# Order of VectorE's two portions in each piece of a fused attention and deformable-sampling loop

### What does this kernel compute?

```python
x = x + _L0_conv_ref(_ln_c(x), ...)            # windowless attention, 8 heads, 1024 tokens
t = _to_tokens(x)
t = t + _L0_ffn_ref(_ln_t(t), ...)             # 8 dense experts
x = _from_tokens(t, x)
x = x + _L1_conv_ref(_ln_c(x), ...)            # deformable: 3x3, 5x5, 7x7 taps

# inside the deformable convolution, for every tap k and pixel:
y0 = jnp.floor(py); x0 = jnp.floor(px)
wy = (py - y0)[:, None]; wx = (px - x0)[:, None]
sampled = v00 * (1 - wy) * (1 - wx) + v01 * (1 - wy) * wx + v10 * wy * (1 - wx) + v11 * wy * wx
return jnp.einsum('bckhw,ck->bchw', sampled, wflat)
```

### What was edited?

In each piece of the loop VectorE's weighting of the gathered patches is moved ahead of its portion of attention or experts, and of the gated sum `finish` of the first image that stands at the first piece of the last visit. `prepare` stays last. The other engines' programs, the first two images ahead of the loop and the `finish` of the second image behind its last piece are as they were.

```diff
                 for slot in range(slots):
                     which, q = divmod(slot, IMAGE_SLOTS)
+                    p, v, u = place_in_pair(slot)
+                    here[slot % BUFFERS] += 16 * sizes[slot]
+                    combine(step, v, pair, u, slot, here[slot % BUFFERS])
                     if q == 0:
                         pre = Chain(pre_steps, dve, 2 * pair + 2 + which)
                     before(pre, q, 2 * pair + 2 + which)
                     if q == IMAGE_SLOTS - 1:
                         pre.end()
-                    p, v, u = place_in_pair(slot)
                     if u == 0 and p == len(visits) - 1:
                         finish(step, 0, pair)
-                    here[slot % BUFFERS] += 16 * sizes[slot]
-                    combine(step, v, pair, u, slot, here[slot % BUFFERS])
                     if u == v.conv.prepare_at:
                         prepare(step, *next_visit(p, pair))
                 finish(step, 1, pair)
```

### What does the profiler show before the change?

The page is one execution under the profiler, slowest core; times in us unless marked ns, Lnnn a source line. Parts: engine busy times, 40 slices in busy tenths (PEclk is TensorE's granted clock), DMA queues, the critical chain, the costliest instruction groups (busy, mean ns, idle before and its releaser), DMA issues. The chain is left out here.

```text
span 18544.5 us, 188107 instructions
## 1 busy us (share of the span) xinstructions
PE 13684.8 (74%) x59492; PEld 8420.2 (45%) x59492; DVE 12216.1 (66%) x14819; ACT 4799.3 (26%) x7494; POOL 10355.8 (56%) x10838
## 2 busy tenths in 40 slices
PE   5787767776777677777667776777677757888877
PEld 3455444543544354445444544544354424444432
DVE  2235775677467756765775577467756777888885
ACT  2422222222222222222222222222222223222235
POOL 0037776777677777777776777677767751000012
PEclk9877776777687677767776777677667768998988
DMA  1012332233223222322332233223322320000000
GB/s 37 19 27 68 84 93 58 69 88 89 54 73 92 77 59 75 95 65 65 81 95 58 69 86 90 54 73 91 84 55 77 91 66 6 0 0 0 0 5 16
DMA packets 791787, 1106.77 MB, mean 60 GB/s; under 512 B 479936, under 2 KB 587553, under 8 KB 789997
## 3 DMA queue, kind: packets, MB, share of 16 engines
q0 software_dynamic: 440320, 864.71, 17.7%
q1 hardware_dynamic: 350536, 230.80, 5.4%
HBM read 1047.77 MB, written 49.00 MB: 59 GB/s over the span
## 5 line engine op out<-in xcount | busy, mean ns | idle before, releaser
L1153 POOL DMA_INDIRECT def_patches<-def2a_table,def_index x3136 | 2989.1, 953 | 1139.4 <-issue 925.9
L1153 POOL DMA_INDIRECT def_patches<-def2b_table,def_index x3136 | 2974.8, 949 | 1004.5 <-issue 938.9
L1799 DVE TENSOR_TENSOR def_patches<-def_patches,def_sums_ps 128x1344 f32<-128x1344 f32 (+3 forms) x1408 | 1975.2, 1403 | 2358.0 <-DMA def_patches<-def1b_table,def_index 756.6
L1295 PE MATMUL pre_ps<-pre_work,attn_value 128*32 128x128 f32 x18432 | 3263.3, 336 | 0.0
L1801 DVE TENSOR_REDUCE def_sums_ps<-def_patches 128x336 f32<-128x1344 f32 (+3 forms) x1408 | 3094.7, 2198 | 48.6
L1295 PEld LDWEIGHTS pre_ps<-pre_work,attn_value 128*32 128x32 f32 x18432 | 2273.4, 135 | 780.5 <-issue 563.6
L1540 ACT ACTIVATE pre_work<-pre_ps 128x512 f32<-128x512 f32 x2304 | 1375.6, 597 | 4335.0 <-PE pre_ps L1285 4312.1
L1285 PE MATMUL pre_ps<-ident,pre_work 128*128 128x128 f32 x9216 | 2033.7, 360 | 557.0 <-ACT pre_work L1533 528.8
L1459 PE MATMUL def_wide_ps<-def_off_w,def_image 128*128 128x98 f32 (+4 forms) x12640 | 2301.8, 318 | 3.6 <-ACT def_image L1593 3.6
L1272 PE MATMUL pre_ps<-attn_turned 64*128 64x512 bf16 x2304 | 867.8, 464 | 1832.8 <-DVE attn_low L1706 1598.2
L1706 DVE CUSTOM_DVE_ANT_0 pre_logits<-pre_ps,attn_bias 128x1024 f32<-128x1024 f32 x1152 | 1410.6, 1224 | 1189.1 <-PE pre_ps L1272 749.2
(11 more groups left out here) (314 smaller groups left out, 14255.3 us busy)
## 6 DMA issues: line engine op xcount, KB each, us to landing
attn_bias<-bias_windows SPq DMA_DIRECT2D x576, 240.0 KB
def_patches<-def2a_table,def_index POOLq DMA_INDIRECT x3136
def_patches<-def2b_table,def_index POOLq DMA_INDIRECT x3136
def_patches<-def1a_table,def_index POOLq DMA_INDIRECT x1600
def_patches<-def1b_table,def_index POOLq DMA_INDIRECT x1600
def_patches<-def0a_table,def_index POOLq DMA_INDIRECT x576
def_patches<-def0b_table,def_index POOLq DMA_INDIRECT x576
def_stage<-mid_normed SPq DMA_DIRECT2D x34, 256.0 KB
```

Source lines behind the costliest of these rows:

```text
L1153: nc.gpsimd.indirect_dma_start(patches[:, n % BUFFERS, (t - first) * s.patch:(t - first + 1) * s.patch], None, v.table[:], bass.IndirectOf ...
L1295: last = nc.tensor.matmul(back[lane:lane + LANE, t * P:t * P + P], value[:, at, h, :], probs_t[:, i % 2, at * P:at * P + P], start=(at == ...
L1799: step.then(v_.tensor_tensor(corners, corners, over(shares, one), ALU.mult))
```

### What were the times without the change?

| what | value |
|---|---|
| median of 3 runs | 18567.21 us (18561.45 to 18573.39) |
| the profiled execution | 18547.02 us, span 18544.5 us, granted clock 0.764 |
| TensorE matmul busy | 13684.8 us (74%) |
| VectorE busy | 12216.1 us (66%) |
| ScalarE busy | 4799.3 us (26%) |
| GpSimd busy | 10355.8 us (56%) |
| GpSimd busy, 8000 to 10000 us | 1433.37 of 2000 us |
| TensorE, VectorE busy, 8000 to 10000 us | 1434.61 and 1315.49 of 2000 us |

### Faster or slower?

New time over old: 1.0084, so slower.

The changed kernel took 18726.33 us (18718.68 to 18736.12, 4 runs) where the kernel before took 18570.3 us (18561.45 to 18582.5, 4 runs): ratio 1.0084, 95% interval 1.0066 to 1.0101. It is slower by 156 us.

The account below looks back on a forecast made before the run. The prediction took GpSimd to bound the loop over image pairs. Delays of 3 us at a pair's end and 5 us after the second 3x3 indices gave 64 us over eight pairs: 18,630 us, range 18,530 to 18,740.

Parts of the forecast that it names:

- GpSimd bounds the loop, and what can change is its waiting, mostly for the indices of the next sampling: Loop over image pairs: 10,624 gathers need some 13,200 us on GpSimd; only its waits, mostly for next sampling's indices, can change.
- The attention falls one piece later against the gathers: VectorE's loop: weighting and attention still alternate; the delay is paid where GpSimd waits for a chain starting from the attention part.
- 3 us per pair where a pair ends: End of a pair: normalization stands between the last weighting, which waits for its gather, and the gated sum; 3 us more.
- 5 us per pair in the second 3x3 visit: Attention part follows a waiting weighting, about 10 us later; TensorE's convolution for 5x5 indices moves, 5 us reach GpSimd.
- The sum, 64 us: Whole loop: the pair-end and second 3x3 delays make 8 us per pair, 64 us over eight pairs.
- The other way: Earlier freed buffers halve GpSimd's 275.2 us of waits for VectorE's sums, TensorE's slack hides delays: about 18,430 us; faster 0.18.

### Why was the prediction right in its direction and short in its size?

The main cause, as the runs showed it: two waits, each about half of the loss of 156 to 171 us. Moving the weighting ahead of the attention portion does not cost VectorE any work; it puts the attention portion, and all that TensorE and ScalarE do after it, one weighting later against the gathers. In most of the 1,408 pieces (176 in each pair of images) that costs nothing. In two places it does. A visit is here one kernel size for one image of a pair: two visits each of 3x3, 5x5 and 7x7 taps, with 8, 24 and 56 pieces.

- In the 3x3 visits TensorE is nearly full, and its convolution makes the indices that GpSimd waits for next. VectorE's attention portions now stand behind weightings that wait up to 8.4 us for gathers; TensorE waited 6.8 us for them in a visit where it had not waited for them at all, and that visit took 114.34 us instead of 105.35, at the same granted clock of 0.69. With the new order in the eight pieces of the second 3x3 visit alone the kernel took 52 us more than before.
- The preparation of the next visit's positions stays last in its piece, and needs a convolution that TensorE makes after its attention portion of the piece before. TensorE had two weightings and an attention portion of VectorE's time for that and has one weighting and an attention portion now, so VectorE waits 4 to 8 us in the second 5x5 and again in the first 7x7 visit of each pair, where it had not waited. It then comes late to the gated sum of the first image five pieces on (in the pair shown 42.3 us after the second 7x7 visit's first gather, 34.4 with the preparation one piece later), and GpSimd waits for buffers: 9.8 to 15.6 us in each of the second 7x7 visits, 14 on average, where it had waited 4.1 to 8.9. With the preparation one piece later the changed kernel took 18642.95 us instead of 18732.51, 89.6 us less, and the second 7x7 visits were as long as before. The two waits of the preparation were taken away together; the loss shows only behind the second of them. The later preparation was not run with the old order everywhere, where the preparation hardly waits in these visits (0.31 us once), so a gain of its own there is not ruled out.

With both taken away (new order in the 5x5 and 7x7 visits only, preparation later) it took another 87.6 us less, 18555.40 us against 18561.78 before, ratio 0.9994 (0.9984 to 1.0004). What each cause is worth depends on the other, though: with the old order in the 3x3 visits the later preparation was worth about 60 us and not 90 (53 us over the kernel before became 6 under it). The new order in the first 3x3 visit has no run of its own.

Point by point:

- *GpSimd bounds the loop, and what can change is its waiting, mostly for the indices of the next sampling.* The first half is borne out: busy times of all engines stayed within 0.4%, and GpSimd's waits for VectorE's indices went from 244.9 to 412.6 us within the loop. "Mostly" was a misreading: within the loop GpSimd waited more for buffers (423 us in the two large rows, 275.2 and 147.9) than for indices, as 1178.6 of the 1423.5 us for indices lie ahead of the loop. The buffer rows fell to 383 us in all, but in the second 7x7 visits the waits for buffers grew, and the prediction did not look there.
- *The attention falls one piece later against the gathers; this is paid only where a chain from the attention ends in a wait of GpSimd.* Borne out: the 5x5 visits lost 8 us in all, and the new order in eight pieces of 176 alone made a third of the loss. The waits that the prediction listed were not all of them: the preparation also ends in a wait of GpSimd.
- *3 us per pair where a pair ends, because the normalization now stands behind the last weighting.* Borne out: the first 3x3 visit, which holds that moment, grew by 20.7 us over the seven pairs behind the first, 3.0 each on average. With the old order in the 3x3 visits this growth stayed.
- *5 us per pair in the second 3x3 visit.* The mechanism was right and the size short: 59.7 us over the same seven pairs, 8.5 each. The delay of the attention portion was as forecast (10.1 us in the pair shown), but TensorE had less work in hand than was assumed: 6.8 us of it became waiting and the visit 9.0 us longer.
- *The sum, 64 us.* This is the step that failed; measured were 156 us, within the range but at its upper edge. The range held because it was wide, not because the sum had the terms: about half of the loss came from one that is not in it. The term left out is the preparation. The prediction followed what VectorE hands to TensorE and not what TensorE has to hand back: `prepare` has no line in the diff, but the time between the attention portion that starts TensorE and the preparation that needs it shrank by one weighting. That was worth 90 us. Also left out was the loop's start: there the first weighting waits 11.89 us for the first gather, and the normalization that opens the pair starts 15.6 us after that gather instead of 0.8; 12.7 us in the first 3x3 visit, once.
- *The other way, buffers freed earlier shorten GpSimd's waits.* The row named for it, 275.2 us, did not halve but grew to 298.0. Buffers did come free earlier in the first 3x3 visit (some 21 us of waiting became 11 to 13), and that was worth nothing, since the next indices were not there any sooner: the wait for them, 11 to 17 us before, became 22 to 25.

One more cause was thinkable: that VectorE and GpSimd disturb each other more in the new order, so that gathers take longer. GpSimd was busy 10,355.8 us before, 10,392.5 and 10,383.8 us in two traces of the changed kernel, and 10,386.0 us in the kernel that was as fast as before, so this does not explain the loss. The Trainium skill (SBUF — State Buffer, section "SBUF: two separate sides") says that VectorE in a two-port mode shuts GpSimd out from writing descriptors; no run here shows it, and these busy times do not need it.

Open stays why the first 7x7 visits became shorter by 2 to 30 us over the eight pairs in all variants, even in that where their order was the old one. In the first trace of the changed kernel the saving sits in one wait of GpSimd for a buffer some 280 us into the visit, 174 us over the eight pairs before and 139 after. TensorE's granted clock may have a part in it: where these visits kept the old order and only pieces 8 to 15 were changed, they took 506.5 to 510.9 us at a clock of 0.75 or 0.76 and 516.4 to 525.5 at 0.74; but in the kernel before one took 509.0 at 0.74 and another 517.3 at 0.75. No run was made for it, and it is smaller than the two causes.

### What carries over to other kernels?

Swapping two portions in a software pipeline shifts one of them by a whole step against everything that was left in place, so list each consumer with a fixed place (here the preparation) and count how much of the other engines' time still lies between it and what starts its input. The wait that grows is often on a line that the diff does not touch; the length of each stage, measured on the engine that bounds the loop, finds it quicker than totals over the whole span. A buffer freed earlier helps only if the producer has something to put into it, as the first 3x3 visit showed.

### What did the runs show of the hardware?

The length of a visit in which TensorE is nearly full differs with the granted clock by about as much as the waits cost. In the kernel before, the second 3x3 visit took either 105.4 to 105.7 or 110.5 us, and the rows differ in the granted clock and in TensorE's busy time:

```profile
1275.40:1381.10 105.70, 99.12 (x480) 75.43 (x478) 35.69 (x68) 24.72 (x42) 67.96 (x73) 0.69 0.19 37
3015.00:3125.50 110.50, 102.92 (x477) 78.56 (x476) 35.67 (x68) 24.96 (x42) 67.93 (x73) 0.66 0.19 36
```

In the changed kernel's first trace this visit of the first pair had a mean clock of 0.63 and took 123.4 us; in its second trace it had 0.67 and took 117.2 us. These means lie between the two levels (1.2 and 2.4 GHz); what the engine did ahead of each change was not followed. Differences of 5 us in one visit of one pair should not be read as an effect. With the new order in pieces 8 to 15 alone, four of the eight second 3x3 visits took 116.9 to 117.0 us at a clock of 0.69, the clock at which such visits took 105.4 to 105.7 before; so the loss there is waiting and not the clock.
